# Key bias as one f32r product over two exact parts, and four of head 1's maxima moved into the value stage

## The diff under test

The bias row is split into an f32r part and its exact remainder. They lie in rows 0 and 32 of a 64-row tile that is zero elsewhere, and one f32r product with a tile of ones adds both; ScalarE makes the first part, GpSimd the second, before the first batch. Head 1's maxima now go in order of tiles: the four short ones (tiles 0 to 3) run in the last part of the value stage in banks 4 and 5, the four long ones beside head 0's scores in two double banks. Head 0's maxima and the projections get other places in the value stage, the splits of the keys follow them, head 1 takes the order of the later heads, and in the first batch the transposes of the attention gate come after the queries.

```diff
@@ -31,7 +31,7 @@
-MAX_ORDER = [4, 0, 5, 1, 6, 2, 7, 3]
+MAX_ORDER = [[4, 0, 5, 1, 6, 2, 7, 3], list(range(T))] + [[4, 0, 5, 1, 6, 2, 7, 3]] * (H - 2)
 KEY_ORDER = [[4, 0, 5, 1, 6, 2, 7, 3]] + [[0, 4, 1, 5, 2, 6, 3, 7]] * (H - 1)
@@ -40,26 +40,24 @@
     ("max", (4,)), ("score", (2,)), ("max", (5,)), ("score", (3,)), ("max", (6, 7)), ("score", (4, 5)),
     ("values", (6, 7)), ("row", ()), ("score", (6, 7)),
 )
-SECOND_ORDER = (
-    ("max", (0, 1)), ("values", (0, 1, 2, 3, 4, 5)), ("max", (2, 3)), ("score", (0, 1)), ("max", (4,)), ("score", (2,)),
-    ("max", (5,)), ("score", (3,)), ("max", (6, 7)), ("score", (4, 5)), ("values", (6, 7)), ("row", ()), ("score", (6, 7)),
-)
+SECOND_ORDER = HEAD_ORDER
 LAST_ORDER = (
     ("values", (0, 1, 2)), ("score", (0, 1)), ("values", (3,)), ("score", (2, 3)), ("values", (4,)), ("score", (4, 5)),
     ("values", (5,)), ("score", (6, 7)), ("values", (6, 7)),
 )
 FIRST_ORDER = (
-    ("score", (0, 1)), ("max", (0, 1)), ("score", (2,)), ("max", (2,)), ("score", (3,)), ("max", (3, 4)), ("score", (4,)),
-    ("max", (5,)), ("score", (5,)), ("max", (6, 7)), ("score", (6, 7)), ("row", ()),
+    ("max", (4,)), ("score", (0, 1)), ("max", (5,)), ("score", (2,)), ("max", (6,)), ("score", (3,)), ("max", (7,)),
+    ("score", (4, 5)), ("row", ()), ("score", (6, 7)),
 )
 VALUE_ORDER = [(t + i, e) for t in range(0, T, 2) for e in range(E) for i in range(2)]
 PICKS = [sum(e > 0 for _, e in VALUE_ORDER[:n]) for n in range(T * E + 1)]
-PROJECTED = {2: 2, 5: 3, 8: 4, 14: 5, 22: 6, 30: 7}
-VALUES_MAX = {10 + 5 * i: i for i in range(T)}
-VALUES_ROW = 49
+PROJECTED = {2: 2, 5: 3, 15: 4, 26: 5, 37: 6, 46: 7}
+VALUES_MAX = {8: 0, 12: 1, 16: 2, 20: 3, 24: 4, 28: 5, 32: 6, 37: 7}
+VALUES_ROW = 43
+VALUES_MAX_2 = {47: 0, 49: 1, 53: 2, 57: 3}
 P_AT = [128 * (T * j - j * (j - 1) // 2) for j in range(T + 1)]
@@ -220,8 +221,9 @@
         mod_sb = sb("mod_sb", [C, 6, B])
         ga_row = sb("ga_row", [128, B, C])
         causal_row = sb("causal_row", [128, N], bf16)
-        ones_sb = sb("ones_sb", [1, 128])
+        ones_sb = sb("ones_sb", [K, 128], f32r)
         half_sb = sb("half_sb", [128, T])
+        bk_parts = sb("bk_parts", [K, C], f32r)
         x_sb, x1_sb = sb("x_sb", [128, T, C]), sb("x1_sb", [128, T, C])
@@ -284,7 +286,11 @@
         def max_slot(h, t):
-            return bank(4, 2) if h == 0 else bank(1, 2) if t >= 4 else bank(0)
+            if h == 0:
+                return bank(4, 2)
+            if h == 1:
+                return bank(4 + t % 2) if t < 4 else bank(1 if t % 2 else 6, 2)
+            return bank(1, 2) if t >= 4 else bank(0)
         def score_slot(j):
@@ -428,15 +434,15 @@
             def batch(last):
                 pool.wait_ge(gate_ready, upto(gate_ready, 1))
                 for t in range(T):
-                    if t == 6:
-                        lower_keys(0)
-                        pool.wait_ge(k_lo_ready, upto(k_lo_ready, 1))
+                    if t in (2, 6):
+                        lower_keys(t // 4)
+                        pool.wait_ge(k_lo_ready, upto(k_lo_ready, 1 + t // 4))
                     done = PICKS[VALUE_ORDER.index((t, E - 1)) + 1]
                     pool.wait_ge(val_picked, upto(val_picked, done))
                     v_t = v_sb[:, t, :, 0:K]
                     g_t = gate[:, t * H:(t + 1) * H].unsqueeze(2).broadcast_to([128, H, K])
                     nc.gpsimd.tensor_tensor(v_t, v_t, g_t, ALU.mult).then_inc(val_ready, 1)
-                lower_keys(1)
+                pool.wait_ge(val_ready, upto(val_ready, T))
                 for h in range(H):
                     pool.wait_ge(k_lo_ready, upto(k_lo_ready, min(h + 2, H)))
                     mask_probabilities(h)
@@ -463,6 +469,11 @@
                 nc.gpsimd.memset(k_l1[other(h).start:other(h).start + 1, h, :].bitcast(f32), 1.0).then_inc(zeros_ready, 1)
                 pool.wait_ge(zeros_ready, 3 + h)
             deviation(0)
+            pool.wait_ge(rstd_ready, upto(rstd_ready, 1))
+            pool.wait_ge(bk_hi_ready, 1)
+            nc.gpsimd.tensor_tensor(bk_parts[K // 2:K // 2 + 1, :], bk_sb[:], bk_parts[0:1, :].bitcast(f32),
+                                    ALU.subtract).then_inc(bk_lo_ready, 1)
+            pool.wait_ge(bk_lo_ready, 1)
             pool.wait_ge(w_hi_ready, 1)
             for i in range(2):
                 nc.gpsimd.tensor_tensor(w_lo[:, i, :], w_once[i], w_hi[:, i, :].bitcast(f32),
@@ -575,9 +586,9 @@
                         upper_parts(1, n // 2 - 5)
                     if n in (16, 46):
                         upper_queries(n // 46)
-                    if n in (36, 38, 40):
+                    if n in (30, 32, 34):
                         act.wait_ge(proj_ready, upto(proj_ready, 4))
-                        upper_parts(2, n // 2 - 18)
+                        upper_parts(2, n // 2 - 15)
                 act.wait_ge(proj_ready, upto(proj_ready, 2 * HP))
                 act.wait_ge(x1_kept, upto(x1_kept, 1))
                 for h in range(H):
@@ -617,6 +628,9 @@
             def upper_values(experts):
                 nc.scalar.activation(v_hi[:, experts, :], v_once[:, experts, :], ACT.Copy).then_inc(v_hi_ready, 1)
+            act.wait_ge(cst_loaded, 16 * 6)
+            act.wait_ge(bk_zeros, 1)
+            nc.scalar.activation(bk_parts[0:1, :], bk_sb[:], ACT.Copy).then_inc(bk_hi_ready, 1)
             modulated()
             exp_keys(4)
             h_natural(0)
@@ -799,10 +813,12 @@
                         maxima(0, (VALUES_MAX[n],))
                     if n == VALUES_ROW:
                         max_row(0)
+                    if n in VALUES_MAX_2:
+                        maxima(1, (VALUES_MAX_2[n],))
                     if n == 6:
                         lower_queries(0)
-                    if n in (33, 43):
-                        lower_queries(1 + n // 43)
+                    if n in (25, 41):
+                        lower_queries(1 + n // 41)
                 v.memset(v_sb[:, :, :, K:K + 1], 1.0).then_inc(mask_ready, 1)
                 def heads_out(h, half):
@@ -816,7 +832,7 @@
                                     rden[:, half, :].unsqueeze(2).broadcast_to([128, 4, K]),
                                     ALU.mult).then_inc(o_ready, 1)
-                maxima(1, range(T))
+                maxima(1, range(4, T))
                 max_row(1)
                 for h in range(1, H):
                     if h + 1 < H:
@@ -884,7 +900,8 @@
             v.memset(half_sb[:], -0.5)
             v.memset(causal_row[:, 0:N - 128], 0.0)
-            v.memset(ones_sb[:], 1.0)
+            v.memset(ones_sb[:].bitcast(f32), 1.0)
+            v.memset(bk_parts[:].bitcast(f32), 0.0).then_inc(bk_zeros, 1)
             h_edges()
             dve.wait_ge(silu_exp_ready, 1)
             link(v.tensor_scalar(sig_sb[:], sig_sb[:], 1.0, None, ALU.add))
@@ -958,7 +975,7 @@
                 transpose_tiles(first, lambda t: hT[:, 1 + t * 128:1 + (t + 1) * 128], hn_ps)
             def key_bias(i, first):
-                mm(bank(first + i), ones_sb[:], bk_sb[:].unsqueeze(1).broadcast_to([1, 4, C]), start=True, stop=True)
+                mm(bank(first + i), ones_sb[:], bk_parts[:].unsqueeze(1).broadcast_to([K, 4, C]), start=True, stop=True)
             def key_tile(n, first):
                 return mm(bank(first + n // 4)[:, n % 4 * C:(n % 4 + 1) * C], hT[:, 1 + n * 128:1 + (n + 1) * 128],
@@ -1047,11 +1064,13 @@
             def batch(last_batch):
                 def max_tile(h, n):
-                    t = MAX_ORDER[n]
+                    t = MAX_ORDER[h][n]
                     if (h, n) == (0, 0):
                         pe.wait_ge(proj_ready, upto(proj_ready, 1))
                     elif h == 0:
                         pe.wait_ge(max_ready, upto(max_ready, n))
+                    elif (h, n) == (1, 4):
+                        pe.wait_ge(proj_ready, upto(proj_ready, 2 * HP))
                     elif n >= 2:
                         pe.wait_ge(max_ready, upto(max_ready, T * h + n - 1))
                     elif n == 0:
@@ -1086,6 +1105,8 @@
                             pe.wait_ge(prob_ready, upto(prob_ready, T * h))
                         pe.wait_ge(maxrow_in, upto(maxrow_in, 16 * (h + 1)))
                     dst, off = score_slot(j)
+                    if (h, n) == (0, 0):
+                        pe.wait_ge(max_ready, upto(max_ready, T + 4))
                     if (h, n) == (0, 1):
                         pe.wait_ge(val_first, upto(val_first, T))
                         pe.wait_ge(val_picked, upto(val_picked, T * (E - 1)))
@@ -1143,8 +1164,9 @@
                         max_tiles(0, (VALUES_MAX[n],))
                     if n == VALUES_ROW:
                         max_row(0)
-
-                pe.wait_ge(max_ready, upto(max_ready, T))
+                    if n in VALUES_MAX_2:
+                        max_tiles(1, (VALUES_MAX_2[n],))
+
                 for h in range(H):
                     if h == 1:
```

(16 more changed lines are left out.)

## The computation

```python
qk = x @ W_qk.T + b_qk                       # attention: b_qk[c:] is the key bias
k = elu(qk[..., c:]) + 1.0
...
q = (x @ w_q).reshape(b, n, HEADS, DIM_HEAD).transpose(0, 2, 1, 3)     # second part
k = (x @ w_k).reshape(b, n, HEADS, DIM_HEAD).transpose(0, 2, 1, 3)
gates = sigmoid((x @ w_gate).reshape(b, n, HEADS, EXPERTS).transpose(0, 2, 1, 3))
gm = one_hot(argmax(gates, axis=-1), EXPERTS) * gates
values = einsum('bhne,ehdk,bnd->bhnk', gm, value_experts, x)
sim = where(causal_mask, finfo.min, einsum('bhid,bhjd->bhij', q * SCALE, k))
attn = softmax(sim, axis=-1)
out = einsum('bhij,bhjk->bhik', attn, values)
out = einsum('bhne,ehkd,bhnk->bhnd', gm, output_experts, out).sum(axis=1)
```

## Where the time went without the edit

| what | value |
|---|---|
| time, median of 3 executions | 983.94 us (983.53 to 984.48) |
| the profiled execution | 982.71 us, span 980.8 us |
| TensorE busy | 936.9 us, 96% of the span |
| VectorE busy | 703.6 us, 72% |
| ScalarE busy | 400.4 us, 41% |
| GpSimd busy | 243.2 us, 25% |
| chain that ended last | TensorE 86%, VectorE 8%, ScalarE 2% |

### One profiled run, no edit

How to read it: one execution, slowest core, us unless ns; L and a number is a source line. 1 busy time by engine, 2 the same in 40 slices (tenths; PEclk the granted TensorE clock), 3 DMA queues, 4 the chain that set the end, 5 groups by cost and what they waited for, 6 DMA issues and landing times.

```text
span 980.8 us, 19333 instructions
## 1 busy us (share of the span) xinstructions
PE 936.9 (96%) x8064; PEld 685.0 (70%) x8064; DVE 703.6 (72%) x1466; ACT 400.4 (41%) x514; POOL 243.2 (25%) x350
## 2 busy tenths in 40 slices
PE   6599899999999989999999989999999998999997
PEld 4487688875568778885547868887555876888643
DVE  4679777757778967756787886776667796775762
ACT  3362367532043257743015426764202533775100
POOL 2601544310101244430010144441001033443000
PEclk9699999999999999999999999999999999999999
DMA  9392000120319000030038400003020900002100
GB/s 253 122 10 1 1 3 2 24 66 1 108 22 2 1 2 3 3 88 1 1 108 24 1 1 2 3 3 88 1 85 16 10 1 1 3 2 62 28 1 21
DMA packets 51225, 28.69 MB, mean 29 GB/s; under 512 B 35137, under 2 KB 47810, under 8 KB 50498
## 3 DMA queue, kind: packets, MB, share of 16 engines
q1 hardware_dynamic: 50994, 27.06, 23.6%
q10 hardware_dynamic: 144, 0.39, 0.1%
HBM read 22.99 MB, written 4.33 MB: 28 GB/s over the span
## 4 chain that ended last, share of the span: by engine, by line
PE 86%; DVE 8%; ACT 2%; issue 2%; POOL 1%; DMA 0%; DVEq 0%; ACTq 0%; POOLq 0%
PE PS L1196 22%; PE PS L1118 15%; PE PS L1099 13%; PE PS L1068 8%; PE PS L1043 5%; PE PS L1137 5%; DVE v_sb L797 5%; PE PS L1139 4%; PE PS L1138 4%; PE PS L947 4%; DVE PS L772 2%; POOL v_lo L401 1%; PE PS L961 1%; PE PS L964 1%; ACT p_sb L595 1%
## 5 line engine op out<-in xcount | busy, mean ns | idle before, releaser
L772 DVE CUSTOM_DVE_ANT_0 PS<-PS,causal_row 128x640 f32<-128x640 f32 (+7 forms) x256 | 191.8, 774 | 82.5 <-PE PS L1068 82.1
L595 ACT ACTIVATE p_sb<-PS 128x768 f32<-128x768 f32 (+7 forms) x256 | 156.0, 648 | 175.0 <-PE PS L1099 174.4
L1196 PE MATMUL PS<-qk,o_w 128*128 128x512 f32 x512 | 226.8, 594 | 0.2 <-DVE o_sb L815 0.2
L797 DVE COPY_PREDICATED v_sb<-p_sb,PS 128x512 f32<-128x512 uint32 x224 | 154.6, 743 | 26.6 <-PE PS L1139 23.7
L1196 PEld LDWEIGHTS PS<-qk,o_w 128*128 128x128 f32 x512 | 94.5, 190 | 107.1 <-issue 103.3
L1118 PE MATMUL PS<-v_sb,p_sb 128*64 128x65 f32 x4608 | 159.5, 227 | 0.0
L1118 PEld LDWEIGHTS PS<-v_sb,p_sb 128*64 128x64 f32 x4608 | 146.3, 141 | 16.9 <-issue 10.4
L421 POOL TENSOR_SCALAR_AFFINE_SELECT p_sb<-p_sb 128x128 f32<-128x128 f32 x256 | 91.0, 368 | 209.1 <-ACT p_sb L595 207.0
L858 DVE SCALAR_TENSOR_TENSOR qk<-k_hh,qk 128x1024 f32<-128x1024 f32 x96 | 113.7, 1220 | 12.5 <-PE PS L1196 7.4
L1099 PE MATMUL PS<-q_hl,k_hh 128*128 128x512 f32 (+3 forms) x384 | 117.3, 360 | 5.4 <-DVE v_sb L797 2.1
L1068 PE MATMUL PS<-k_hh,q_hl 128*128 128x512 f32 (+3 forms) x384 | 106.7, 365 | 5.9 <-DVE mrow L779 2.7
(11 more groups left out here) (137 smaller groups left out, 991.2 us busy)
## 6 DMA issues: line engine op xcount, KB each, us to landing
k_hh<-sel_rows SPq DMA_DIRECT2D x24, 256.0 KB, 5.2
v_lo<-v_lower SPq DMA_DIRECT2D x3, 2048.0 KB, 7.9
x_sb<-x SPq DMA_DIRECT2D x4, 512.0 KB, 4.8
qk<-v_exp SPq DMA_DIRECT2D x1, 2048.0 KB, 10.1
o_w<-o_exp SPq DMA_DIRECT2D x4, 512.0 KB, 14.2
v_lower<-v_lo SPq DMA_DIRECT2D x1, 2048.0 KB, 6.2
q_hl<-sel_rows SPq DMA_DIRECT2D x8, 256.0 KB, 3.9
out<-v_sb SPq DMA_DIRECT2D x4, 512.0 KB, 3.2
```

The costliest lines, as they stand in the source:

```text
L595: nc.scalar.activation(p_sb[:, h % 2, P_AT[j]:P_AT[j + 1]], src, ACT.Exp, scale=SCALE).then_inc(prob_ready, 1)
L772: v.tensor_tensor_reduce(keys_of, keys_of, causal_row[:, N - 128 * (t + 1):N], 1.0, -3e38, ALU.add, ALU.max, m8[:, h % 2, t:t + 1]).then_i ...
L797: v.copy_predicated(v_sb[:, t, :, 0:K], pick, tiles(value_slot(n), K)).then_inc(val_picked, 1)
L1196: last = mm(bank(i), o_w[:, n, :], z[:, n % Z_SLOTS, i * 512:(i + 1) * 512], start=n == 0, stop=n == HP * E - 1)
```

## On the chip

Run time went down by 1.8%.

The kernel after takes 965.26 us (median; 964.41 to 966.33), the kernel before, measured beside it, 983.69 us. The ratio is 0.9816 with a 95% interval of 0.9804 to 0.9829: 18.4 us less, where 17 were forecast, and inside the range of 960 to 975 us.

The account below looks back on a forecast made before the run. The prediction took TensorE to bound the kernel wherever the change acts, 96% busy. Its terms, 3.8 + 3 + 12 = 19 us, were cut to 17 for new stalls in the value stage: 967 us, range 960 to 975.

Parts of the forecast that it names:

- The chain of eight maxima sets the stage of head 0's scores: Stage of head 0's scores: VectorE's maxima set the pace; with four left, 11.2 us fall to about 7.5.
- The size of that term: Head 0's scores: 11.2 to about 7.5 us, less 0.6 in the value stage; 3 us net per batch, 12 over four.
- The key bias in the output stages: Output stages of three later batches: each bank's bias falls from 0.87 to 0.24 us, saving 3.8 us.
- The key bias in the prologue: Prologue: four fp32 bias records hold TensorE 3.7 us and gate transposes leave this place; 3 us saved.
- three foreseen terms: Key bias in output stages 3.8 us, key bias in prologue 3 us, shorter stage of head 0's scores 12 us.
- The way in which it could have been slower: Value stage: moved maxima and respread projections stall value products over 5 us a batch; about 988 us, chance of slower 0.04.

## Afterwards

### Why the prediction was right, and which terms were off

The main cause of the 18.4 us is the move of the four short maxima. With them gone from it, the stage of head 0's scores (from the last value product to the first probability-value product) takes 8.7 us in place of 11.5 in each of four batches, together 11.5 us; with the four put back beside the scores, in the order and banks of before, the stage took 11.5 to 11.9 us again and the kernel 977.0 us. The value stages give 3.6 of it back. The key bias adds 3.7 us in the output stages and 1.5 in the prologue of the traced pair, and 4.2 us are falls of TensorE's granted clock that no longer come at the start of the head stretches (from there to the output stage). These add up to the 17.3 us between the two traced executions; the rest of the 18.4 is the difference between them and the medians.

- **The chain of eight maxima sets the stage of head 0's scores: shown for the move as a whole.** This was the prediction's reading. With useless products in its waits, TensorE's records there grew from 8.7 to 11.3 us and the stage stayed at 11.5 to 11.7 us, so TensorE's work did not set it; with the four maxima moved it fell to 8.7 us. Before, the end of the stage was this chain (timeline of TensorE before, batch 1):

```profile
353.00 0.27 PE L1077 MATMUL PS<-cst,m 128*8 128x128 f32 x1 [0.85 <-DVE m L772]
```

  TensorE waited 0.85 us for the last maximum, and 0.68 us more for the row. The chain was not VectorE's alone. Busy time in that stage before, batch 1 (columns as in the other tables of this kind: TensorE, its weight loads, VectorE, ScalarE, GpSimd, granted clock):

```profile
343.00:354.50 11.50, 8.67 (x41) 6.06 (x39) 7.58 (x20) 6.66 (x10) 7.83 (x12) 1.00 0.00 1
```

  VectorE was busy 7.58 of the 11.5 us and waited 0.46, 0.35 and 0.31 us for TensorE's next long product, as the four long maxima shared one double bank. The same change gives them two, and starts the first of them with the stage and not 2.2 us into it; the run that put the four maxima back undid all three, so their shares are not separated. What TensorE waits for now is the softmax (timeline of TensorE after, batch 1):

```profile
344.83 0.62 PE L1120 MATMUL PS<-q_hl,k_hh 128*128 128x256 f32 x2 [0.31 <-ACT p_sb L606]
...
345.67 0.27 PE L1096 MATMUL PS<-cst,m 128*8 128x128 f32 x1
...
346.70 0.61 PE L1120 MATMUL PS<-q_hl,k_hh 128*128 128x128 f32 x2 [0.58 <-ACT p_sb L606]
```

  The row's transpose no longer waits, and the last scores wait 0.31 and 0.58 us for ScalarE's exponentials of earlier scores, which free their banks. TensorE's records fill 7.6 of the 8.7 us.

- **The size of that term: too large.** From the last value product to head 2's first maximum the prediction took 11.2 us to 7.5, with 0.6 us of cost in the value stage, 3 us net per batch and 12 in all. Measured, to the same record, it went from 11.2 to 8.4, and the value stage cost 0.9 us, so about 2 us net per batch and 7.9 in all. The guess of 7.5 us left out the two waits for the exponentials, which together are the 0.9 us that it was short; no run took them away. In the value stage the four moved maxima cost 0.65 us, near the 0.6 of the sum: with them put back it took 56.66 us in place of 57.31. The other 0.3 us stayed in that run and are a new wait less two old ones: head 0's first maximum now comes two value products earlier and TensorE stands 1.0 us ahead of it, until VectorE has made the lower part of the queries (timeline after, batch 1, VectorE and then TensorE):

```profile
290.70 1.22 DVE L799 TENSOR_TENSOR q_hl<-qk,q_hl 64x1024 fp32r<-64x1024 f32 x1
...
292.02 0.53 PE L1087 MATMUL PS<-k_hh,q_hl 128*128 128x512 f32 x2 [0.81 <-issue]
```

  The lower part is done at 291.92 us and the maximum starts at 292.02. In its place the waits late in the value stage are gone (0.6 us for a pick, and 0.3 us around the row of head 0's maxima).

- **The key bias in the output stages: right to 0.1 us.** The forecast was 0.63 us per bank, 3.8 us in all; measured were 1.24 us per batch, 3.7 in all. The timelines of TensorE in batch 0, first before, then after:

```profile
217.00 1.12 PE L961 MATMUL PS<-bk_sb,ones_sb 1*128 1x512 f32 x2
218.05 1.16 PE L964 MATMUL PS<-wqk_sb,hT 128*128 128x128 f32 x8
```

```profile
213.60 0.49 PE L978 MATMUL PS<-bk_parts,ones_sb 64*128 64x512 f32 x1
214.02 1.16 PE L981 MATMUL PS<-wqk_sb,hT 128*128 128x128 f32 x8
```

  From the bias to the keys 1.05 us pass before and 0.42 after. The Trainium skill, page "FP8 and Floating Point Precision", section "TensorE Precision Notes", says that true fp32 takes four passes through the array; the saving fits that, as 0.87 us for 512 columns in fp32 stand against 0.23 to 0.24 in f32r.

- **The key bias in the prologue: half of the term in this pair.** The forecast was 3 us. The key products did start 3.15 us earlier, and the first projection 2.4 us earlier, but the first value product only 1.5 us. Both losses come from TensorE's pace. The 16 records of the key products ran 0.21 us apart throughout after, and before only up to 20.0 us and then 0.11 us apart, so they took 3.6 us in place of 2.8. The projections took 4.6 us in place of 3.75: more of them ran before the clock rose. TensorE before, then after (projection products; in each, a pair at the slow pace and the pair in which the pace changes):

```profile
49.79 1.05 PE L1043 MATMUL PS<-h_hi,w_lo 128*128 128x512 f32 x2
50.64 0.67 PE L1043 MATMUL PS<-p_rounded,w_hi 128*128 128x512 f32 x2
```

```profile
47.41 1.05 PE L1060 MATMUL PS<-h_hi,w_lo 128*128 128x512 f32 x2
...
49.97 0.76 PE L1060 MATMUL PS<-h_hi,w_lo 128*128 128x512 f32 x2
```

  The slow pace, 0.43 us for 512 columns, ends when the granted clock goes from 0.50 to 1.00, at 50.7 us before and 50.2 us after. That instant moves from one traced execution to the next, so a single pair is a poor price. In the traces of the two other kernels with the old bias the key products start at 17.9 us as before, but the clock rose at 53.7 us (waits filled) and 51.9 us (maxima alone), and the first value product came at 54.29 and 53.43 us in place of 52.55. With the new bias it came at 51.03, 50.72 (bias alone) and 51.58 us (maxima put back). By the means of three against three the term is 2.3 us, nearer to the forecast, and with it the parts of the whole gain come to 18.1 us.

- **The clock: a term that the prediction lacked.** In the kernel before and with the bias alone a fall of the granted clock makes the head stretch that it meets 1.2 to 1.6 us longer; with the four maxima put back it was 0.5 to 0.8 us. In the traced executions a fall started at the end of the 11.5 us stage in 7 of 12 batches (three of before, one with the bias alone, three with the maxima put back), of the 8.7 us stage in 0 of 8, and of the 11.5 us stage with its waits filled in 0 of 4. All seven started 11.1 to 12.0 us behind the stage's first record; TensorE's records there leave 2.8 us idle, in pieces of at most 0.85 us. The granted clock over the whole span, which is on record for every execution, goes the same way: 0.979 to 0.986 in 17 executions of the kernel before, 0.984 to 0.986 with the maxima put back, 0.99 in all six of the kernel after; between them lie 0.986 to 0.990 with the maxima alone and 0.985 to 0.990 with the waits filled, whose traces have falls in output stages.

  That ties the falls to the stage with its waits, but not to it alone. With nothing but the bias changed the stage was the same, and yet two of the three falls were gone (0.987 to 0.989 over the span in all four executions). The batches of one execution are not independent trials either: the three falls of before come 235.5 us apart, and a batch takes 235.6 us, so a fall that meets one batch can meet the next at the same place; the bias alone shortens the batch to 232.9 us. How much of the 4.2 us is the shorter stage's, and how much the shorter batch's, is not shown.

  This term is why the whole change gained 18 us although two of its three foreseen terms were too large: 7.9 + 3.7 + 1.5 is 13.1 us, and the falls made up 4.2. The prediction held so near its 17 us by that compensation, which is luck; with the foreseen terms alone the time would have been about 971 us, still inside its range. The Trainium skill, page "TensorE: Matmul & The Clock Gate", section "Part 1: The HAM clock gate", says that the monitor which gates the clock looks at windows that run freely, so that the same kernel meets it differently from one run to the next. The traces fit this: equal stages with equal idle time had a fall in one batch and none in another (granted clock 0.54 and 1.00 with the bias alone).

- **The way in which it could have been slower: it didn't come.** The fear was a VectorE too full late in the value stage, which would stall the value products by over 5 us a batch. It was busy 7.23 of 8.50 us there after the change, less than the 8.15 of before, and TensorE had no gap. Before, a split of the queries (1.22 us), head 0's last maximum and its row fell just ahead of this stretch or into it; the same change had moved all three forward. The value stage grew by 0.9 us and not by 5.

Open is what decides in which batch a fall comes. With the waits filled the clock fell at three other places of the traced execution, two of them inside output stages with TensorE busy throughout, and this kernel's single times spread over 6.4 us. Open is also what the second double bank and the earlier start of head 1's long maxima are worth by themselves: no kernel had them with all eight maxima beside the scores. The 1.0 us wait of head 0's first maximum was read from the trace; a kernel without it was not run.

### What to carry to other kernels

Where a stage is set by a chain on a second engine and the stage ahead of it is bound by TensorE, move part of the chain forward and make room by moving older work of the second engine forward too; price the move by the gap that closes and by the waits that are left (here those for the exponentials, 0.9 us above the guess). After each such move look at the granted clock behind the stage as well: here a stage with many short waits of TensorE had a fall at its end in 7 of 12 batches, for 0.5 to 1.6 us each. Work saved while TensorE still runs at its lower level may come back only in part: the key products started 3.15 us earlier, and the first value product 1.5 us in one pair of traces and 2.3 us by the means of three. So price such a stretch from several traces.

### What the runs showed of the hardware that was not expected

- The granted clock fell to the lower level at the end of a stage in which no single wait of TensorE was over 0.85 us and the records covered 8.7 of 11.5 us, each time 11.1 to 12.0 us behind its first record; one fall cost 0.5 to 1.6 us.
- A fall also came where TensorE was busy throughout: 0.57 over 4.0 us of an output stage of fp32 products, in the kernel with the filled waits. There were three such falls, two in this kernel and one with the maxima alone, and all three started 10.2 to 10.6 us behind the first product of the output stage, with no wait of TensorE in that time.
- In the prologue the eight key products of 128 columns (16 records) took 3.58 us after and 2.79 us before (start to the next work's start), while the column of the granted clock shows 1.00 in both. The traces have no clock record ahead of 19.5 us (after) and 20.0 us (before), and the column shows 1.00 there; before, the pace went from 0.21 to 0.11 us a record at just 20.0 us. The spacing of the records, not that column, tells the pace there.
